# Corner stage with channels on partitions: tokens transposed on TensorE, overlapping views for the products, scan by channel

## The chip, the cores and the metric

The kernel runs on one core of one Trainium2 chip. The metric is device time in microseconds of one execution: the median of the timed runs of the whole program. A profiled execution gives the trace, from which every duration below comes. Differences of less than half a per cent or so are within what repeated runs of this kernel show.

## The reference, cut to what matters

The input is one image `x` of 256 x 256 tokens with 128 channels. Layer 0 is an attention along the rows of the image; layer 1 is a gated circular convolution with 7 x 7 kernels per channel, followed by a scan of eight steps and a projection:

```python
x = x + _L0_conv_ref(_gn(x), ...)              # attention, layer 0
xn = _gn(x)                                    # group norm, 32 groups of 4 channels, over the whole image
gate_A = sigmoid(circular_conv(gA, xn)); gate_B = sigmoid(circular_conv(gB, xn))
a_t = ifft(broadcast(fft(A_kernel))) * gate_A  # the 7 x 7 kernel itself, around token (0, 0), 0 elsewhere
b_t = circular_conv(B_kernel, xn) * gate_B
log_z = -softplus(-a_t); log_coeffs = -softplus(a_t)
log_values = log_z + log(softplus(b_t) + 1e-6) # the same values in each of the T = 8 steps
h = exp(heinsen_scan_log(log_coeffs, log_values)[-1])
out = x + h @ W_out + b_out
```

`a_t` is zero except at the 49 tokens within three rows and three columns of token (0, 0), counted around the image's edges. Wherever it is zero the scan has a closed form with one constant factor. The 49 tokens are the corner; a stage of its own computes them exactly.

## The kernel before, in words

The program is a row of stages, each a block of five engine programs, with a barrier of all engines between one and the next: setup, statistics, layer norm, attention over the 256 rows, corner, convolution, output. Attention writes the result of layer 0 to DRAM twice: as rows (`x1`, in the trace `x_rows`) and cut into blocks with a margin (`x1h`, in the trace `x_halo`), which the convolution reads. On GpSimd it sums up the deviations and squares in `acc`, from which layer 1's group norm follows.

`corner_stage` does four things. (1) It finishes the group norm: VectorE folds `acc`, TensorE averages over partitions, ScalarE takes the root, and VectorE spreads `gn_a`, `mean0` and `xscale`, which the convolution needs as well. (2) It computes three 7 x 7 convolutions at the 49 corner tokens, which read 13 x 13 tokens around token (0, 0). (3) It runs the gates and the scan on the 49 tokens in logarithm-free form, projects them with `w2` and leaves the 49 finished rows in `corner`, which the output stage stores last. (4) SyncE copies the first and last eight rows of `x1h` into its margins (two DMAs from DRAM to DRAM, 4 x 4 x 16384 floats each), which must be there before the convolution starts.

Before the change the corner tokens lie on partitions (49 of 128). Four DMAs gather the 13 x 13 square into a DRAM scratch (`square`, in the trace `corner_square`); seven DMAs with overlapping windows load from it, for each token, its 49 neighbours with 128 channels, `co_patch`, 6272 floats on each of 49 partitions; the three kernels are broadcast to 49 partitions, `co_kern`, of the same size. VectorE normalises the patch in two passes, multiplies it by each kernel and reduces over the 49 taps with a stride of 128 floats. The scan then runs on tiles of 49 partitions x 128 channels, and TensorE transposes the result ahead of the projection.

The order on each engine is as written in the code. `Chain.step` makes VectorE wait for its own instruction just issued; `Chain.link` only counts it. A DMA's completion adds 16 to its semaphore. ScalarE's function tables are loaded where a function needs another table.

## Time and profile before

| What | us |
|---|---|
| median of three timed runs | 3801.49 |
| lowest and highest of them | 3783.63, 3802.2 |
| the profiled execution, its own time | 3794.79 |
| span of its trace | 3792.7 |
| TensorE busy in the span | 2936.9 |
| VectorE busy in the span | 2563.5 |
| ScalarE busy in the span | 2191.5 |
| GpSimd busy in the span | 1844.4 |

The profiled execution's time is 2.1 us more than its span, which runs from its first to its last instruction in the trace. Busy times of engines overlap, and as shares of the whole span they are means over stages with different limits; what a change in one stage is worth is read from that stage's own rows. In the rows further down PE is TensorE, PEld its weight load, DVE VectorE, ACT ScalarE, POOL GpSimd and SP SyncE; SPq is SyncE issuing a DMA. L998 is line 998 of the kernel before.

### The profile page before, as it was taken

What the parts mean: (1) busy time and instruction counts of PE and PEld (TensorE: products, weight loads), DVE (VectorE), ACT (ScalarE), POOL (GpSimd) and SP (SyncE); (2) the same over time, 40 slices, a digit from 0 to 9 for tenths busy, and PEclk for the clock granted to TensorE, in tenths of its full rate; (3) what the DMA queues carried; (4) which work ended last, traced back from release to release, by engine and by line L of the source; (5) the groups of instructions that cost most, each with busy time, mean ns of one, the idle gap of its engine ahead of it and who ended that gap; (6) DMA issues with size and microseconds to landing.
All of it is one profiled execution on the core that took longest, in us unless ns stands there. A gap on an engine that the chain in (4) does not pass through costs nothing. (4 is left out here: it accounts for less than half of the span.)

```text
span 3792.7 us, 100190 instructions
## 1 busy us (share of the span) xinstructions
PE 2936.9 (77%) x28695; PEld 2557.8 (67%) x28695; DVE 2563.5 (68%) x8195; ACT 2191.5 (58%) x5951; POOL 1844.4 (49%) x1899
## 2 busy tenths in 40 slices
PE   0266767999999999999999999307989898935565
PEld 0266666777777777777777777206989898934554
DVE  6899996888888888888888888485545454412222
ACT  0133333888888888888888888303555555522222
POOL 0377773444444444444444444226656665303444
PEclk9999999999999999999999999758999999968899
DMA  7344442333333333333333333328484848356654
GB/s 291 142 149 146 141 138 78 71 76 77 77 77 76 77 76 77 77 77 77 76 76 76 77 76 78 100 55 151 123 158 134 167 134 159 95 218 247 247 191 183
DMA packets 660342, 457.27 MB, mean 121 GB/s; under 512 B 312231, under 2 KB 591034, under 8 KB 652843
## 3 DMA queue, kind: packets, MB, share of 16 engines
q1 hardware_dynamic: 644062, 354.44, 36.9%
q10 hardware_dynamic: 16128, 100.67, 6.9%
q8 instruction: 112, 1.84, 0.2%
q14 instruction: 40, 0.33, 0.0%
HBM read 271.28 MB, written 170.15 MB: 116 GB/s over the span
## 5 line engine op out<-in xcount | busy, mean ns | idle before, releaser
L843 ACT ACTIVATE at_p<-at_p,at_top 128x256 f32<-128x256 f32 x2048 | 1018.3, 499 | 257.1 <-DVE at_top L756 226.5
L756 DVE CUSTOM_DVE_ANT_0 at_p<-at_s,nbias 128x256 f32<-128x256 f32 x2048 | 751.4, 414 | 276.4 <-issue 147.7
L1193 PE MATMUL cv_cp<-cv_tk,cv_xc 128*128 128x96 f16 (+1 forms) x4608 | 691.5, 259 | 114.9 <-issue 55.5
L1193 PEld LDWEIGHTS cv_cp<-cv_tk,cv_xc 128*128 128x128 f16 x4608 | 549.4, 157 | 117.9 <-issue 110.0
L1193 PE MATMUL cv_cp<-cv_tk,cv_xl 128*128 128x36 f16 (+1 forms) x4608 | 622.5, 220 | 5.1 <-issue 5.1
L886 POOL TENSOR_TENSOR at_rb<-at_rec,half 128x256 f32<-128x256 f32 x256 | 158.4, 619 | 895.4 <-DVE at_rec L771 895.4
L1193 PEld LDWEIGHTS cv_cp<-cv_tk,cv_xl 128*128 128x128 f16 x4608 | 564.9, 154 | 9.2 <-issue 6.3
L676 PE MATMUL at_ptp<-ident,at_p 128*128 128x128 f32 x4096 | 531.5, 273 | 1.9 <-ACT at_pt L851 1.3
L676 PEld LDWEIGHTS at_ptp<-ident,at_p 128*128 128x128 f32 x4096 | 470.7, 141 | 29.4 <-ACT at_p L843 2.6
L1169 POOL TENSOR_TENSOR cv_raw<-cv_raw,mean 128x1024 f32<-128x1024 f32 x80 | 244.6, 3058 | 356.9 <-DMA cv_raw<-x_halo 356.9
L843 ACT ACTIVATION_READ_ACCUMULATOR at_p<-at_p,at_top 128x1 f32 x2048 | 385.7, 188 | 0.0
L661 PE MATMUL at_s<-at_qk 32*128 32x256 f32 x4096 | 293.3, 398 | 85.4 <-ACT at_gate L835 84.4
L765 DVE COPY at_pt<-at_ptp 128x512 f32<-128x512 f32 x512 | 349.4, 682 | 0.8 <-PE at_ptp L676 0.8
L1470 DVE TENSOR_TENSOR ou_res<-ou_res,ou_op 128x512 f32<-128x512 f32 x128 | 88.1, 688 | 341.5 <-POOL ou_res L1406 337.3
L851 ACT ACTIVATE at_pt<-at_ptp 128x512 f32<-128x512 f32 x512 | 295.8, 578 | 2.0 <-PE at_ptp L676 2.0
L1406 POOL TENSOR_TENSOR ou_res<-ou_res,bout 128x512 f32<-128x512 f32 x128 | 165.0, 1289 | 259.4 <-DMA ou_res<-x_rows 259.3
L661 PEld LDWEIGHTS at_s<-at_qk 32*128 32x128 f32 x4096 | 197.9, 184 | 126.8 <-issue 125.6
L1450 ACT ACTIVATE ou_ht<-ou_tp,ou_eps 128x512 f32<-128x512 f32 x128 | 88.0, 688 | 336.1 <-PE ou_tp L1429 336.0
L689 PE MATMUL at_or<-at_pt,at_v 128*32 128x256 f32 x4096 | 274.1, 385 | 1.8 <-ACT at_pt L851 1.3
L1419 PE MATMUL ou_op<-w,ou_ht 128*128 128x128 f32 x1024 | 153.1, 296 | 143.1 <-DVE ou_res L1470 133.6
L362 PE MATMUL no_zp<-ident,no_n 128*128 128x128 f32 x512 | 125.8, 426 | 165.8 <-DVE no_n L343 165.3
L1236 ACT ACTIVATE cv_h<-cv_cp,kscale 128x512 f32<-128x512 f32 x128 | 87.4, 696 | 270.2 <-PE cv_cp L1193 269.9
(148 smaller groups left out, 6253.0 us busy)
## 6 DMA issues: line engine op xcount, KB each, us to landing
cv_raw<-x_halo SPq DMA_DIRECT2D x80, 512.0 KB, 6.1
st_x<-in_x_dram SPq DMA_DIRECT2D x8, 4096.0 KB, 12.2
no_x<-in_x_dram SPq DMA_DIRECT2D x512, 64.0 KB
zn_transposed<-no_z ACTq DMA_DIRECT2D x64, 512.0 KB, 3.2
at_znt<-zn_transposed SPq DMA_DIRECT2D x256, 128.0 KB, 2.2
at_x<-in_x_dram SPq DMA_DIRECT2D x512, 64.0 KB
x_rows<-at_x SPq DMA_DIRECT2D x512, 64.0 KB
x_halo<-at_x SPq DMA_DIRECT2D x512, 64.0 KB
```

The costliest lines, as they stand in the source:

```text
L661: last = nc.tensor.matmul(s_ps[h][:, j, :], qk[u % RING][lo:lo + DH, 0, j * P:(j + 1) * P], qk[u % RING][lo:lo + DH, 1, :], start=True, st ...
L676: last = nc.tensor.transpose(pt_ps[h % 2][:, k, j * P:(j + 1) * P], probs[s][:, h, j, k * P:(k + 1) * P], b["ident"][:, :])
L689: last = nc.tensor.matmul(or_ps[lo:lo + DH, 0, :], v[u % RING][:, k, lo:lo + DH], pt[u % 2][h][:, k, :], start=(k == 0), stop=(k == WT - 1 ...
L756: last = dve.tensor_tensor_reduce(out=probs[u % 2][:, h, j, :], in0=s_ps[h][:, j, :], in1=b["nbias"][:, j, h, :], scale=1.0, scalar=3.0e38 ...
L765: dve.tensor_copy(pt[u % 2][h][:, :, :], pt_ps[h % 2][:, :, :]).then_inc(pt_odd, 1)
L843: last = act.activation(row, row, ACT.Exp, scale=-1.0, bias=top[u % 2][:, j, h:h + 1], accum_out=tot[u % 2][:, j, h:h + 1])
L851: act.activation(pt[u % 2][h][:, :, :], pt_ps[h % 2][:, :, :], ACT.Copy).then_inc(pt_even, 1)
L886: pool.tensor_tensor(rb[u % 2][:, :, :], rec[u % 2][:, :].unsqueeze(2).to_broadcast([P, WT * HEADS, DH]), b["half"][:, :].rearrange("p (a ...
L1169: pool.tensor_tensor(flat, flat, mean, ALU.subtract).then_inc(centred, 1)
L1193: last = nc.tensor.matmul(to, blocks, taps, start=last is None, stop=(high == 1 and arow == 2 and side == 1))
L1406: pool.tensor_tensor(r[:, :, :], r[:, :, :], bcast_rows(b["bout"][:, :], QW), ALU.add).then_inc(biased, 1)
L1419: last = nc.tensor.matmul(op[i % 2][:, (QW - 1 - j) * C:(QW - j) * C], ht[i % 2][:, j * P:(j + 1) * P], b["w2"][:, :], start=True, stop=True)
```

## The change

The corner stage is turned around: channels lie on partitions (128 of 128), tokens and taps along the free dimension.

- Tokens: the 13 x 13 square is loaded straight from `x1`, 26 DMAs of six or seven tokens (13 rows, each cut at the image's edge), into `co_rows`, tokens on partitions. TensorE transposes it in two pieces into PSUM, and one VectorE instruction normalises it into `co_xh`, 128 channels x 169. The scratch `corner_square`, its four DMAs and the seven window loads are gone. `co_x1` (49 tokens) is loaded in 14 pieces instead of one.
- Kernels: two are loaded as they are (128 channels x 49 taps); of the gate kernel and of `kA`, which are given taps first, TensorE makes the transposes. The three broadcasts to 49 partitions are gone.
- Products: the 49 neighbours of seven tokens are an overlapping view of `co_xh`, so a product is 7 instructions of 343 elements for each kernel, and a reduction runs over 49 contiguous values for each of the 49 tokens.
- Mean and scale by channel: `gsum` is spread over channels (`co_byc`), and three one-column matmuls put sums and `mean0` on partitions by channel.
- Scan: on 128 x 49 instead of 49 x 128; its result is the projection's operand as it stands, so the copy, the transpose on TensorE and the copy back are gone. The sum of `co_x1` with `bout` stands ahead of the scan.
- ScalarE: one table that holds both the exponential and the logarithm is loaded by hand after the absolute value.

The halo copies stay last on SyncE, behind 44 small loads instead of 16 larger DMAs.

```diff
--- before.py
+++ after.py
     S = 2 * TAPS - 1
+    SPLIT = 9
...
+        def pb(name, shape):
+            return ctx.enter_context(nc.psum_tensor(name, shape, F32))
...
-        tot = sb("co_tot", [P, 2, G])
-        rs = sb("co_rs", [P, 4, G])
+        by_c = sb("co_byc", [P, 2, G, GC])
+        tot = sb("co_tot", [P, 2, G + 1])
+        rs = sb("co_rs", [P, 4, G + 1])
         m0 = sb("co_m0", [P, G])
-        patch = sb("co_patch", [K2, K2, C])
-        kern = [sb(f"co_kern{i}", [K2, K2, C]) for i in range(3)]
-        conv = sb("co_conv", [K2, 3, C])
-        at = sb("co_at", [K2, C])
+        mc = sb("co_mc", [C, 1])
+        rows = [sb(f"co_rows{i}", [n * S, C]) for i, n in enumerate((SPLIT, S - SPLIT))]
+        xh = sb("co_xh", [C, S, S])
+        kern = [sb(f"co_kern{i}", [C, K2]) for i in range(3)]
+        flat = [sb(f"co_flat{i}", [K2, C]) for i in range(2)]
+        prod = [sb(f"co_prod{i}", [C, TAPS, TAPS, K2]) for i in range(3)]
+        conv = sb("co_conv", [C, 3, K2])
+        at = sb("co_at", [C, K2])
         x1c = sb("co_x1", [K2, C])
-        w = [sb(f"co_w{i}", [K2, C]) for i in range(8)]
-        ht = sb("co_ht", [C, K2])
-        ps = ctx.enter_context(nc.psum_tensor("co_ps", [P, 2, G], F32))
-        tp = ctx.enter_context(nc.psum_tensor("co_tp", [C, K2], F32))
-        op = ctx.enter_context(nc.psum_tensor("co_op", [K2, C], F32))
-        halo_done, square_done, patch_in, kern_in, small_in = (sem(f"co_{x}") for x in
-                                                               ("halo", "square", "patch", "kern", "small"))
+        w = [sb(f"co_w{i}", [C, K2]) for i in range(7)]
+        ps, pc, tp, kp, op = (pb("co_ps", [P, 2, G]), pb("co_pc", [C, 3]), pb("co_tp", [C, S * S]), pb("co_kp", [C, 2, K2]),
+                              pb("co_op", [K2, C]))
+        halo_done, kern_in, flat_in, rows_in, x1_in = (sem(f"co_{x}") for x in ("halo", "kern", "flat", "rows", "x1"))
...
+        def wrapped(first, n):
+
+            return [(0, N - first, first), (first, 0, n - first)]
 
         @block.sync
         def _(sp):
-            sq = d["square"]
-            for dst, src, n in ((0, N - R - R, R + R), (R + R, 0, R + R + 1)):
-                for dst2, src2, n2 in ((0, N - R - R, R + R), (R + R, 0, R + R + 1)):
-                    sp.dma_start(sq[dst:dst + n, dst2:dst2 + n2, :], d["x1"][src:src + n, src2:src2 + n2, :])\
-                        .then_inc(square_done, 16)
-            for i in range(3):
-                sp.dma_start(kern[i][:, :, :].rearrange("p t c -> p (t c)"), d["taps"][i].rearrange("t c -> (t c)")
-                             .partition_broadcast(K2)).then_inc(kern_in, 16)
-            sp.dma_start(at[:, :], d["kA"]).then_inc(small_in, 16)
-            sp.wait_ge(square_done, 64)
-            sp.dma_start(x1c[:, :], sq[R:R + TAPS, R:R + TAPS, :]).then_inc(small_in, 16)
+            for i, name in ((1, "gB"), (2, "kB")):
+                sp.dma_start(kern[i][:, :], d[name]).then_inc(kern_in, 16)
+            sp.dma_start(flat[0][:, :], d["taps"][0]).then_inc(flat_in, 16)
+            sp.dma_start(flat[1][:, :], d["kA"]).then_inc(flat_in, 16)
+            for a in range(S):
+                to, a0 = (rows[0], a) if a < SPLIT else (rows[1], a - SPLIT)
+                for c0, w0, n in wrapped(2 * R, S):
+                    sp.dma_start(to[a0 * S + c0:a0 * S + c0 + n, :], d["x1"][(a - 2 * R) % N, w0:w0 + n, :]).then_inc(rows_in, 16)
             for a in range(TAPS):
-                rows = sq[a:a + TAPS].rearrange("t u c -> t (u c)")
-                window = bass.AP(rows.tensor, rows.offset, [[C, TAPS], [S * C, TAPS], [1, TAPS * C]])
-                sp.dma_start(patch[a * TAPS:(a + 1) * TAPS, :, :], window).then_inc(patch_in, 16)
+                for c0, w0, n in wrapped(R, TAPS):
+                    sp.dma_start(x1c[a * TAPS + c0:a * TAPS + c0 + n, :], d["x1"][(a - R) % N, w0:w0 + n, :]).then_inc(x1_in, 16)
 
             sp.dma_start(d["x1h"][:, 0:BH], d["x1h"][:, N:N + BH]).then_inc(halo_done, 16)
             sp.dma_start(d["x1h"][:, N + BH:HPAD], d["x1h"][:, BH:2 * BH]).then_inc(halo_done, 16)
...
...
             ch.step(dve.tensor_tensor(sums[:, :, :], b["acc"][:, :, 0:C], b["acc"][:, :, C:2 * C], ALU.add))
-            dve.tensor_reduce(gsum[:, :, :], sums[:, :, :].rearrange("p a (g c) -> p a g c", c=GC), AX.X, ALU.add)\
-                .then_inc(gsum_ready, 1)
+            ch.step(dve.tensor_reduce(gsum[:, :, :], sums[:, :, :].rearrange("p a (g c) -> p a g c", c=GC), AX.X, ALU.add))
+            dve.tensor_copy(by_c[:, :, :, :], gsum[:, :, :].unsqueeze(3).to_broadcast([P, 2, G, GC])).then_inc(gsum_ready, 1)
             dve.wait_ge(mean_ready, 1)
-            ch.step(dve.tensor_scalar(tot[:, :, :], ps[:, :, :], SC, None, ALU.mult))
+            ch.step(dve.tensor_scalar(tot[:, :, 0:G], ps[:, :, :], SC, None, ALU.mult))
+            ch.step(dve.tensor_scalar(tot[:, :, G], pc[:, 0:2], SC, None, ALU.mult))
             ch.step(dve.tensor_tensor(rs[:, 0, :], tot[:, 0, :], tot[:, 0, :], ALU.mult))
             ch.step(dve.tensor_tensor(rs[:, 1, :], tot[:, 1, :], rs[:, 0, :], ALU.subtract))
             dve.tensor_scalar(rs[:, 2, :], rs[:, 1, :], GN_EPS, None, ALU.add).then_inc(var_ready, 1)
 
-            ch.step(dve.tensor_tensor(m0[:, :], tot[:, 0, :], b["mean0"][:, :].rearrange("p (g c) -> p g c", c=GC)[:, :, 0],
+            ch.step(dve.tensor_tensor(m0[:, :], tot[:, 0, 0:G], b["mean0"][:, :].rearrange("p (g c) -> p g c", c=GC)[:, :, 0],
                                       ALU.add))
+            ch.step(dve.tensor_tensor(mc[:, :], tot[:, 0, G:G + 1], pc[:, 2:3], ALU.add))
...
             ch.step(dve.tensor_scalar(b["xscale"][:, :], b["gn_a"][:, :], XSCALE, None, ALU.mult))
-            dve.wait_ge(patch_in, 16 * TAPS)
-            ch.step(dve.tensor_tensor(patch[:, :, :], patch[:, :, :], bcast_rows(b["mean0"][0:K2, :], K2), ALU.subtract))
-            ch.step(dve.tensor_tensor(patch[:, :, :], patch[:, :, :], bcast_rows(b["gn_a"][0:K2, :], K2), ALU.mult))
-            dve.wait_ge(kern_in, 48)
+            dve.wait_ge(kern_ready, 1)
+            ch.step(dve.tensor_copy(kern[0][:, :], kp[:, 0, :]))
+            ch.step(dve.tensor_copy(at[:, :], kp[:, 1, :]))
+            dve.wait_ge(rows_ready, 1)
+            ch.step(dve.tensor_scalar(xh[:, :, :], tp[:, :].rearrange("c (a b) -> c a b", b=S), mc[:, 0:1],
+                                      rs[:, 0, G:G + 1], ALU.subtract, ALU.mult))
+            dve.wait_ge(kern_in, 32)
             for i in range(3):
-                ch.step(dve.tensor_tensor(kern[i][:, :, :], kern[i][:, :, :], patch[:, :, :], ALU.mult))
-                dve.tensor_reduce(conv[:, i, :], kern[i][:, :, :].rearrange("p t c -> p c t"), AX.X, ALU.add)\
+                for a in range(TAPS):
+                    row = xh[:, a:a + TAPS, :]
+                    window = bass.AP(row.tensor, row.offset, [list(row.ap[0]), [1, TAPS], [S, TAPS], [1, TAPS]])
+                    taps = kern[i][:, :].rearrange("c (t u) -> c t u", u=TAPS).unsqueeze(1).to_broadcast([C, TAPS, TAPS, TAPS])
+                    ch.link(dve.tensor_tensor(prod[i][:, a].rearrange("c b (t u) -> c b t u", u=TAPS), window, taps, ALU.mult))
+                ch.wait()
+                dve.tensor_reduce(conv[:, i, :], prod[i][:, :, :, :].rearrange("c a b k -> c (a b) k"), AX.X, ALU.add)\
                     .then_inc(conv_ready, 1)
 
             dve.wait_ge(gates, 2)
-            dve.wait_ge(small_in, 32)
+            dve.wait_ge(conv_ready, 3)
             ch.step(dve.tensor_tensor(w[2][:, :], at[:, :], w[0][:, :], ALU.mult))
             dve.tensor_tensor(w[3][:, :], conv[:, 2, :], w[1][:, :], ALU.mult).then_inc(b_ready, 1)
+            dve.wait_ge(x1_in, 2 * TAPS * 16)
+            ch.step(dve.tensor_tensor(x1c[:, :], x1c[:, :], b["bout"][0:K2, :], ALU.add))
 
             dve.wait_ge(sp_ready, 3)
             ch.step(dve.scalar_tensor_tensor(w[6][:, :], w[3][:, :], 0.0, w[6][:, :], ALU.max, ALU.add))
...
             ch.step(dve.tensor_tensor(w[6][:, :], w[6][:, :], w[4][:, :], ALU.mult))
 
             for i in range(3):
-                ch.step(dve.scalar_tensor_tensor(w[6][:, :], w[5][:, :], 1.0, w[6][:, :], ALU.add, ALU.mult))
+                last = dve.scalar_tensor_tensor(w[6][:, :], w[5][:, :], 1.0, w[6][:, :], ALU.add, ALU.mult)
                 if i < 2:
+                    ch.step(last)
                     ch.step(dve.tensor_tensor(w[5][:, :], w[5][:, :], w[5][:, :], ALU.mult))
-            ch.step(dve.tensor_copy(w[7][:, :], w[6][:, :]))
-            dve.tensor_tensor(x1c[:, :], x1c[:, :], b["bout"][0:K2, :], ALU.add).then_inc(h_ready, 1)
-            dve.wait_ge(t_done, 1)
-            dve.tensor_copy(ht[:, :], tp[:, :]).then_inc(ht_ready, 1)
+            last.then_inc(h_ready, 1)
             dve.wait_ge(o_done, 1)
             ch.step(dve.tensor_tensor(b["corner"][:, :], op[:, :], x1c[:, :], ALU.add))
...
             act.activation(w[6][:, :], w[3][:, :], ACT.Abs).then_inc(act_own, 1)
             act.wait_ge(act_own, 1)
+            act.preload_act_table_set("natural_log_exp_and_others")
             act.activation(w[6][:, :], w[6][:, :], ACT.Exp, scale=-1.0).then_inc(act_own, 1)
             act.wait_ge(act_own, 2)
             act.activation(w[6][:, :], w[6][:, :], ACT.Ln, bias=1.0).then_inc(sp_ready, 1)
 
         @block.tensor
         def _(pe):
+            pe.wait_ge(flat_in, 32)
+            for i in range(2):
+                last = nc.tensor.transpose(kp[:, i, :], flat[i][:, :], b["ident"][0:K2, 0:K2])
+            last.then_inc(kern_ready, 1)
             pe.wait_ge(gsum_ready, 1)
             nc.tensor.matmul(ps[:, :, :].rearrange("p a g -> p (a g)"), b["mean_w"][:, :],
-                             gsum[:, :, :].rearrange("p a g -> p (a g)"), start=True, stop=True).then_inc(mean_ready, 1)
+                             gsum[:, :, :].rearrange("p a g -> p (a g)"), start=True, stop=True)
+            for i, of in enumerate((by_c[:, 0].rearrange("p g c -> p (g c)"), by_c[:, 1].rearrange("p g c -> p (g c)"),
+                                    b["mean0"][:, :])):
+                last = nc.tensor.matmul(pc[:, i:i + 1], of, b["mean_w"][:, 0:1], start=True, stop=True)
+            last.then_inc(mean_ready, 1)
+            pe.wait_ge(rows_in, 2 * S * 16)
+            for i, (r0, n) in enumerate(((0, SPLIT), (SPLIT, S - SPLIT))):
+                last = nc.tensor.transpose(tp[:, r0 * S:(r0 + n) * S], rows[i][:, :], b["ident"][0:n * S, 0:n * S])
+            last.then_inc(rows_ready, 1)
             pe.wait_ge(h_ready, 1)
-            nc.tensor.transpose(tp[:, :], w[7][:, :], b["ident"][0:K2, 0:K2]).then_inc(t_done, 1)
-            pe.wait_ge(ht_ready, 1)
-            nc.tensor.matmul(op[:, :], ht[:, :], b["w2"][:, :], start=True, stop=True).then_inc(o_done, 1)
+            nc.tensor.matmul(op[:, :], w[6][:, :], b["w2"][:, :], start=True, stop=True).then_inc(o_done, 1)
```

On SyncE, the corner stage's whole queue before; `co_kern` are the broadcast kernels and `co_patch` the windows.

```order
L955 DMA corner_square<-x_rows 6x768
L955 DMA corner_square<-x_rows 6x896
L955 DMA corner_square<-x_rows 7x768
L955 DMA corner_square<-x_rows 7x896
L958 DMA co_kern<-in_taps_dram 49x6272 x3
L960 DMA co_at<-in_kA_dram 49x128
L962 DMA co_x<-corner_square 49x1x128 [waits co_square]
L966 DMA co_patch<-corner_square 7x7x896 x7
L968 DMA x_halo<-x_halo 4x4x16384
L969 DMA x_halo<-x_halo 4x4x16384
L920 UNCONDITIONAL_BRANCH [waits co_halo]
```

And now; the pair of L969 stands 13 times and the pair of L972 seven times.

```order
L963 DMA co_kern<-in_gB_dram 128x49
L963 DMA co_kern<-in_kB_dram 128x49
L964 DMA co_flat<-in_taps_dram 49x128
L965 DMA co_flat<-in_kA_dram 49x128
L969 DMA co_rows<-x_rows 6x128
L969 DMA co_rows<-x_rows 7x128
...
L972 DMA co_x<-x_rows 3x128
L972 DMA co_x<-x_rows 4x128
...
L974 DMA x_halo<-x_halo 4x4x16384
L975 DMA x_halo<-x_halo 4x4x16384
L921 UNCONDITIONAL_BRANCH [waits co_halo]
```

The halo copies have moved behind 44 issues of a few KB each, none of which waits; before, 16 issues stood ahead of them, one with a wait.

On VectorE, from the end of the statistics to the gates, before:

```order
L992 TENSOR_SCALAR xscale<-gn_a 128x128 [waits co_chain]
L994 TENSOR_TENSOR co_patch<-co_patch,mean 49x6272 [waits co_patch,co_chain]
L995 TENSOR_TENSOR co_patch<-co_patch,gn_a 49x6272 [waits co_chain]
L998 TENSOR_TENSOR co_kern<-co_kern,co_patch 49x6272 [waits co_kern,co_chain]
L999 TENSOR_REDUCE co_conv<-co_kern 49x128 [waits co_chain]
...
L1004 TENSOR_TENSOR co_w<-co_at,co_w 49x128 [waits co_small,co_gates]
```

And now, the same stretch (`co_kp` and `co_tp` are what TensorE transposed, kernels and tokens):

```order
L1000 TENSOR_SCALAR xscale<-gn_a 128x128 [waits co_chain]
L1002 COPY co_kern<-co_kp 128x49 [waits co_kernr,co_chain]
L1003 COPY co_at<-co_kp 128x49 [waits co_chain]
L1005 TENSOR_SCALAR co_xh<-co_tp,co_mc,co_rs 128x169 [waits co_rowsr,co_chain]
L1013 TENSOR_TENSOR co_prod<-co_xh,co_kern 128x343 [waits co_kern,co_chain]
L1013 TENSOR_TENSOR co_prod<-co_xh,co_kern 128x343 x6
L1015 TENSOR_REDUCE co_conv<-co_prod 128x49 [waits co_chain]
...
L1020 TENSOR_TENSOR co_w<-co_at,co_w 128x49 [waits co_convr,co_gates]
```

The wait for DMA landings (`co_patch`) is replaced by one for TensorE (`co_rowsr`), and eight long instructions by one short one, 21 short products and three reductions.

## Rows read from the trace of the kernel before

**Rows 1.** Windows by stage: us, engines' busy time (instructions), granted TensorE clock, DMA share, GB/s.

```profile
480.00:2415.00 1935.00, 1788.96 (x16902) 1441.88 (x16903) 1572.77 (x6365) 1560.19 (x5222) 957.07 (x1375) 1.00 0.33 79
2415.00:2560.00 145.00, 1.45 (x5) 0.68 (x5) 90.54 (x38) 10.32 (x16) 24.32 (x10) 0.50 0.28 81
2600.00:3400.00 800.00, 684.66 (x9058) 677.99 (x9056) 381.97 (x263) 403.92 (x362) 420.36 (x143) 0.93 0.61 148
```

**Rows 2.** Timeline: start us, us, engine, line, out<-in, times [idle before <-releaser].

```profile
2413.78 3.05 SPq L955 DMA_DIRECT2D corner_square<-x_rows  x4
2454.58 6.68 DVE L994 TENSOR_TENSOR co_patch<-co_patch,mean 49x6272 f32<-49x6272 f32 x1 [36.69 <-DMA co_patch<-corner_square]
2519.75 0.27 DVE L1004 TENSOR_TENSOR co_w<-co_at,co_w 49x128 f32<-49x128 f32 x1
2528.76 0.28 DVE L1021 TENSOR_TENSOR corner<-co_op,co_x 49x128 f32<-49x128 f32 x1 [0.76 <-PE co_op L1047]
2529.73 19.88 SPq L1113 DMA_DIRECT2D cv_raw<-x_halo  x7
2581.47 0.64 PE L1193 MATMUL cv_cp<-cv_tk,cv_xc 128*128 128x256 f16 x2 [52.75 <-DMA cv_xl<-cv_xc]
```

**Rows 3.** VectorE's groups by form: shapes xcount | busy us, mean ns | idle before.

```profile
L999 DVE TENSOR_REDUCE co_conv<-co_kern 49x128 f32<-49x6272 f32 x3 | 31.8, 10609 | 0.1
L998 DVE TENSOR_TENSOR co_kern<-co_kern,co_patch 49x6272 f32<-49x6272 f32 x3 | 20.0, 6677 | 0.0
L975 DVE TENSOR_TENSOR co_sums<-acc 128x256 f32<-128x256 f32 x1 | 0.4, 424 | 4.4 <-PEq L515 4.4
L976 DVE TENSOR_REDUCE co_gsum<-co_sums 128x64 f32<-128x256 f32 x1 | 0.4, 420 | 0.0
```

**Rows 4.** Timeline of VectorE in the statistics stage.

```profile
55.84 6.31 DVE L225 BATCH_NORM_STATS2 st_st<-st_x 128x256 f32 x19 [2.00 <-DMA st_x<-in_x_dram]
```

**Rows 5.** Timeline of SyncE's DMA issues at the start, in the corner stage, at the end.

```profile
0.74 0.42 SPq L122 DMA_DIRECT2D su_raw<-in_gB_dram  x1
1.22 0.42 SPq L122 DMA_DIRECT2D su_raw<-in_kB_dram  x1
2418.07 0.30 SPq L960 DMA_DIRECT2D co_at<-in_kA_dram  x1
2418.42 0.83 SPq L962 DMA_DIRECT2D co_x<-corner_square  x1
2419.29 14.21 SPq L966 DMA_DIRECT2D co_patch<-corner_square  x7
3787.00 4.40 SPq L1395 DMA_DIRECT2D out_dram<-corner  x14
```

**Rows 6.** Lines L122 and L966 alone: issue to landing; issues, ns min/median/max.

```profile
DMA to landing us min/median/max: 1.8/2.0/2.2
...
L966 SPq DMA_DIRECT2D co_patch<-corner_square x7: 293/305/7101, 2419.3 to 2426.4; - x7
```

**Rows 7.** Timeline of the corner stage's tail.

```profile
2520.38 0.31 ACT L1031 ACTIVATE co_w<-co_w 49x128 f32<-49x128 f32 x1 [17.45 <-DVE co_w L1005]
2521.10 1.28 ACT L1035 ACT_TABLE_LOAD   x1
2522.72 1.28 ACT L1037 ACT_TABLE_LOAD   x1
2524.36 0.28 DVE L1008 SCALAR_TENSOR_TENSOR co_w<-co_w 49x128 f32<-49x128 f32 x1 [4.02 <-ACT co_w L1037]
2528.06 0.66 PE L1047 MATMUL co_op<-w,co_ht 128*49 128x128 f32 x2 [0.30 <-DVE co_ht L1019]
```

**Rows 8.** Windows of 2 us, columns as in rows 1.

```profile
2456.00:2458.00 2.00, 0.00 (x0) 0.00 (x0) 2.00 (x1) 0.00 (x0) 0.00 (x0) 0.50 0.23 98
2460.00:2462.00 2.00, 0.00 (x0) 0.00 (x0) 1.97 (x2) 0.00 (x0) 0.00 (x0) 0.50 0.30 131
2530.00:2532.00 2.00, 0.00 (x0) 0.00 (x0) 1.32 (x1) 0.00 (x0) 0.00 (x0) 0.50 0.47 99
```

7 lines of the change are left out of this document (3 added, 4 removed).

## The prediction, made before the changed kernel had run

> **What bounds the kernel now.** I read the stages first, by windows over the whole span. Attention keeps TensorE busy 1789 of 1935 us and the convolution keeps it busy 685 of 800 us; the corner stage and the start of the convolution between them (2415 to 2560 us) hold 1.45 us of TensorE work in 145 us [rows 1]. Then the timeline of that gap. The stage's first instruction on SyncE is the DMA issue at 2413.78; VectorE ends the stage at 2528.76 + 0.28 = 2529.04; a barrier of all engines follows and SyncE issues the first load of the convolution at 2529.73, 0.69 us later; TensorE begins at 2581.47 [rows 2]. Nothing of the next stage can start before the barrier, so the stage's length counts in full: 2529.73 - 2413.78 = 115.95 us.
>
> What fills it is VectorE. It stands idle for 36.69 us, from 2417.89 to 2454.58, until the seven `co_patch` loads have landed; then it works without a gap to 2519.8, and a short tail of ScalarE, VectorE and TensorE runs to 2529.04 [rows 2, 7]. The work is two passes over the patch and three products of 6272 elements per partition, about 6.68 us each, and three reductions at 10.61 us [rows 2, 3].
>
> **Price of a VectorE element.** 6272 elements take 6.677 us and 256 take 0.424 [rows 3], so an element costs (6677 - 424)/(6272 - 256) = 1.04 ns and the fixed part is 0.16 us. An instruction that does not wait for the one ahead hides part of that: 19 statistics of 256 elements took 6.31 us [rows 4], so (6.31 - 0.42)/18 = 0.327 us apart, which is 256 x 1.04 ns plus 0.06. A reduction over contiguous groups costs the same as a product (0.420 for 256); the one over stride C costs 10.609/6272 = 1.69 ns an element [rows 3].
>
> **The change, front end: when the tokens are there.** SyncE now issues four small loads, 26 row loads, 14 loads of `co_x1`, then the two halo copies. Prices: 0.48 us for a load on 128 partitions (0.74 to 1.22), 0.35 for one on 49 (2418.07 to the next at 2418.42: 0.30 and the gap), and 4.40/14 = 0.314 for stores of three and four rows at the kernel's end, which are the nearest kin of loads of six and seven [rows 5]. The first row load leaves at 2413.78 + 0.95 + 0.70 = 2415.43, the 26th at 2415.43 + 25 x 0.314 = 2423.3, and it lands 2.0 us later (small loads took 1.8 to 2.2) [rows 6]: 2425.3. The two ends of an issue are 0.31 and 0.83 us (2418.42 for `co_x`, which holds a wait too) [rows 5]; I take 0.314, whose shape is nearest.
>
> Meanwhile the statistics run. TensorE first waits for `flat_in` (two transposes, nothing else is queued behind but the mean), so the mean's matmul goes out near 2415.1 + 2.0 + 0.5 = 2417.6 instead of 2414.8. Three one-column matmuls come after it, and VectorE has three more small steps; with about 1.5 us for the three matmuls (each two weight loads) and 0.25 a step, the chain that ended at 2417.89 ends near 2423. That is 2 us ahead of the rows, so it costs nothing; if the rows were on time earlier, these 2 us would be the next thing late.
>
> After the rows: two transposes of 117 and 52 columns. Two instructions of 128 columns took 0.66 [rows 7] at the granted clock of 0.50 (1.2 GHz) that TensorE has all through this gap, after attention ended [rows 1]; with own weight loads 0.7 to 1.3, I take 0.9. `co_xh` out of PSUM: 0.16 + 169 x 1.04 ns and two scalar operands, 0.4. Products start at 2426.6.
>
> **Middle.** 21 products of 343 elements do not wait for each other: 0.357 + 0.06 = 0.42 us each. Three reductions of 2401 contiguous elements: 0.16 + 2.50 = 2.66. Per kernel 7 x 0.42 + 2.66 + 0.04 = 5.64 us, 16.9 for the three, where 65.2 us stood (2519.8 - 2454.6). The trace has no product whose operand steps through overlapping runs of seven. Lower bound: the contiguous price. Upper bound: elements at twice the price and reductions at 1.69 ns, 21 x 0.357 + 3 x 2401 x 0.65 ns = 7.5 + 4.7 = 12.2 us more. I take the lower, because strides of the bn_stats operand (runs of four, stride C) did not raise its 1.04 ns [rows 4]. End of reductions: 2443.5.
>
> **Tail.** Two products of 49 elements, 0.45 us. ScalarE from 2520.38 to the 2524.36 of its reader took 3.98, of it two table loads of 1.28 [rows 7]; one goes, and five activations on 49 instead of 128 elements give some 0.3: 2.4. Eight dependent VectorE steps at 0.16 + 0.05 + 0.03 = 0.24 are 1.9. The transposed copy and its TensorE step go; the last matmul and sum stay at 0.06 + 0.66 + 0.04 + 0.28 = 1.05 [rows 7]. VectorE ends at 2443.5 + 0.45 + 2.4 + 1.9 + 1.05 = 2449.3. The sum with `bout` moves ahead of the scan, into ScalarE's 2.4 us, where it costs nothing; without that cover it would be 0.3.
>
> **The copy behind it.** The two halo copies are issued last, at 2415.43 + 40 x 0.314 = 2428.0. Once alone (2456 to 2462) they show a DMA share of 0.23 to 0.30 and 98 to 131 GB/s [rows 8], about four of sixteen engines. Together they are 2 x 4 x 4 x 16384 x 4 bytes = 2.10 MB; at a mean near 109 GB/s that is 19.3 us. The convolution's first loads, issued at 2529.73, show a share of 0.47 between 2530 and 2532 [rows 8], so bytes move about 1.4 us after an issue, and the halo lands near 2428.0 + 1.4 + 19.3 = 2448.7, 0.6 us ahead of VectorE. SyncE waits for it before the barrier: it is a floor, so making VectorE faster by more than 0.6 us would give nothing.
>
> The Trainium skill (DMA: Bandwidth & Descriptors, "Why a DMA increments its semaphore by 16 and not by 1") lets a copy run on the largest number up to 16 that divides the slowest dimension of both sides; the halo's is 4, so four engines however idle the rest are. The trace's share agrees; by an estimate, sixteen engines would land it some 14 us sooner, and the forecast, which VectorE sets, would not move.
>
> **The sum.** The stage ends at 2449.3 + 0.69 = 2450.0 instead of 2529.73: 79.7 us less. Against the profiled execution's own 3794.79 that is 3715.1. The three timed runs have a median of 3801.49 and go from 3783.63 to 3802.2, so this execution stands 6.7 us below the median: from there it would be 3721.8. I say 3718, between. About 0.5% (19 us), as wide as the runs' own spread, is what a measurement here can tell from no change.
>
> **Rivals.**
> 1. The window operand is dear on VectorE. For it: no row shows such an operand, and the strided reduction shows a price that a layout can add. Against: strided statistics at the plain price. It gives 12.2 us back: 3727.
> 2. Every small load costs SyncE 0.83 us, as `co_x` did. Then the halo is issued at 2415.43 + 40 x 0.83 = 2448.6, lands at 2469.3, and the convolution starts at 2470.0: 59.7 us saved, 3735. Against: the 14 stores at 0.314.
> 3. Small loads go one at a time, each as long as it takes to land, 2.0 us [rows 6]; the seven patch issues averaged 14.21/7 = 2.03 [rows 5], which speaks for it. 44 x 2.0 = 88 us, halo issued at 2501.8, landed 2522.5, convolution at 2523.2: 6.5 us saved, 3788, no change that can be told. Against: the 14 stores went out in 4.40 us, where one after the other they would take 28.
>  The Trainium skill's rule for this side (same page, the section on measured HBM to SBUF transfers) says to batch transfers to 1 MiB and that those under 64 KB are ruled by descriptors; these are 3 and 3.5 KB. The trace agrees that each is poor in bytes, but what counts here is 44 issues on one queue.
> 4. Slower: SyncE's queue stalls. One patch issue took 7.10 us where the median was 0.305 [rows 6]. Each such stall among the 40 small loads pushes the halo by 6.8 us. Saved are 79.7, so it turns at 12 stalls; 15 of them give +102 us, 3817. For it: stalls exist in this stage. Against: the loads ahead of that stall carried 25 KB a row over 49 rows three times, these carry seven rows of 512 bytes.
> 5. The change shortens the stage, but later stages give it back: the DRAM scratch `corner_square` goes, `x1_halo` may lie elsewhere, and its loads may run otherwise. No row speaks for it; a tenth more on the first load's 5 us at each start would be nothing, so I price it at half the gain, 3755.
>
> **Chances.** Forecast 0.70; dear windows 0.13; dear issues 0.08; given back 0.04; one at a time 0.03; stalls 0.02. Faster by over 0.5%: the first four less a little, 0.94; within 0.5%: 0.04; slower: 0.02. The range: the floor set by the halo, 3714, on the lowest of the timed runs (11.2 below the profiled one) is 3703; the dear windows at 3727 on the highest (7.4 above) is 3735, and part of the dear issues takes it to 3738. So 3702 to 3738.
>
> **What would show it.** SyncE: the second halo copy issued near 2429, no small load over 0.5 us. VectorE: first product near 2426.6, its wait ended by TensorE's transposes and these by DMA; products at about 0.5 us each and 0.42 apart; reductions 2.66. One table load between Abs and the logarithm. The first `cv_raw` load near 2450, and everything after it as long as now. Wrong would be: products above 0.6 us (rival 1); rows landed after 2430 (2, 3, 4); the last wait of the stage on the halo by more than 2 us, which would mean that the copy, not VectorE, has become the stage.

## The result, and the profile after

| What | before | after |
|---|---|---|
| median of the timed runs, us | 3798.97 | 3699.11 |
| lowest and highest, us | 3783.63, 3802.2 | 3696.18, 3703.48 |
| profiled execution, its own time and span, us | 3794.79, 3792.7 | 3696.89, 3695.1 |

The ratio is 0.9749, with an interval of 0.9723 to 0.9775. Faster was forecast, by 79.7 us of the profiled execution; it became 97.9 us, and the median lies 2.9 us below the low end of the range.

The timeline of the corner stage after the change, from the four engines that work in it (columns as in [rows 2]):

```profile
2413.55 0.36 SPq L963 DMA_DIRECT2D co_kern<-in_gB_dram  x1
2415.14 8.74 SPq L969 DMA_DIRECT2D co_rows<-x_rows  x26
2423.92 4.68 SPq L972 DMA_DIRECT2D co_x<-x_rows  x14
2428.66 0.76 SPq L974 DMA_DIRECT2D x_halo<-x_halo  x1
2429.46 0.66 SPq L975 DMA_DIRECT2D x_halo<-x_halo  x1
...
2421.63 0.21 DVE L1003 COPY co_at<-co_kp 128x49 f32<-128x49 f32 x1
2425.02 0.73 PE L1071 MATMUL co_tp<-ident,co_rows 117*128 117x117 f32 x2 [6.32 <-DMA co_rows<-x_rows]
2425.87 0.45 DVE L1005 TENSOR_SCALAR co_xh<-co_tp,co_mc,co_rs 128x169 f32<-128x169 f32 x1 [4.03 <-PE co_tp L1071]
2426.36 3.07 DVE L1013 TENSOR_TENSOR co_prod<-co_xh,co_kern 128x343 f32<-128x343 f32 x7
2429.46 2.65 DVE L1015 TENSOR_REDUCE co_conv<-co_prod 128x49 f32<-128x2401 f32 x1
...
2440.79 2.65 DVE L1015 TENSOR_REDUCE co_conv<-co_prod 128x49 f32<-128x2401 f32 x1
2444.57 1.28 ACT L1051 ACT_TABLE_LOAD   x1
2446.49 0.21 DVE L1026 SCALAR_TENSOR_TENSOR co_w<-co_w 128x49 f32<-128x49 f32 x1 [2.29 <-ACT co_w L1054]
2449.16 0.28 DVE L1037 TENSOR_TENSOR corner<-co_op,co_x 49x128 f32<-49x128 f32 x1 [0.76 <-PE co_op L1074]
...
2452.42 0.93 SPq L1140 DMA_DIRECT2D cv_raw<-x_halo  x2
2503.40 0.64 PE L1220 MATMUL cv_cp<-cv_tk,cv_xc 128*128 128x256 f16 x2 [54.28 <-DMA cv_xl<-cv_xc]
```

The 36.69 us of idle time on VectorE [rows 2] have become 4.03, and the three 10.61 us reductions [rows 3] are three of 2.65. VectorE ends at 2449.16 + 0.28 = 2449.44. But the next stage's first load is not issued 0.69 us later, as it was before [rows 2], but 2.98 us later: the stage ends with the halo copy. The waits of SyncE (who waited for whom, at which line: us in all, times, longest) say so:

```profile
SPq L921 <- DMA x_halo<-x_halo: 21.7, 1, 21.7
```

From the first load of the stage to the first of the next one it is 2452.42 - 2413.55 = 38.87 us instead of 115.95: 77.1 us shorter.

That leaves about 20 us. They lie in the convolution, whose code was not touched: from its first matmul to its last it took 760.2 us before and 740.8 after. The view of the convolution's matmuls tells it, by start of the first and last and by what TensorE's idle time ahead of them ended with. Before:

```profile
L1193 PE MATMUL cv_cp<-cv_tk,cv_xc x4608: 212/244/436, 2581.5 to 3341.6; 128*128 128x256 f16 x128, 128*128 128x96 f16 x64
...
  issue: 60.6, 15
  DMA cv_xl<-cv_xc: 52.7, 1
```

After:

```profile
L1220 PE MATMUL cv_cp<-cv_tk,cv_xc x4608: 210/244/436, 2503.4 to 3244.1; 128*128 128x256 f16 x128, 128*128 128x96 f16 x64
...
  DMA cv_xl<-cv_xc: 73.2, 4
  issue: 25.9, 10
```

A matmul takes as long as before (median 244 ns). What shrank are pauses in which TensorE waited for nothing that the profile shows ("issue"). TensorE's program in this stage is a loop of two turns inside a loop of four chunks. A turn is straight code for two strips of 576 matmuls, 1152 matmuls with as many weight loads. The pauses stand above all where the program jumps back: after a chunk's second strip (the inner loop; "second turn" from here on) and after its fourth ("chunk end"). After the first strip ("first turn") no jump stands, and after the third no kernel pauses. Two of before, a second turn and a chunk end, in the timeline of TensorE:

```profile
2681.29 0.65 PE L1193 MATMUL cv_cp<-cv_tk,cv_xc 128*128 128x256 f16 x2 [5.92 <-issue]
...
2777.29 0.65 PE L1193 MATMUL cv_cp<-cv_tk,cv_xc 128*128 128x256 f16 x2 [10.10 <-issue]
```

The same two of after:

```profile
2601.95 0.64 PE L1220 MATMUL cv_cp<-cv_tk,cv_xc 128*128 128x256 f16 x2 [2.87 <-issue]
...
2693.56 0.65 PE L1220 MATMUL cv_cp<-cv_tk,cv_xc 128*128 128x256 f16 x2 [5.53 <-DMA cv_xl<-cv_xc]
```

The second pause is now so short that a load ends it last, which is why part of the idle time has moved to the DMA line. Measured from the start of one matmul to the start of the next, the second turns of the four chunks went from 24.4 to 13.3 us in all, the three chunk ends from 29.4 to 19.5, the first turns from 7.2 to 10.9: 17.3 of the 19.4 us. The rest of the span is as before: 0.8 us less from the first load to the first matmul, 0.1 us less after the last.

These 19.4 us are those of one pair of traces, and 760.2 is the longest of before's kind: of all kernels below, three traces with the loop in its old place took 755.6 us in the mean, six with the loop where the change put it 737.5.

One more row of the page differs, in its list of DMA queues (packets, MB, share). Before:

```profile
q8 instruction: 112, 1.84, 0.2%
```

After:

```profile
q8 instruction: 105, 1.72, 0.2%
```

So a packet of this queue is 1.84 MB / 112 = 16.4 KB of instructions, and seven fewer were fetched although the program has 67 instructions more in the trace. All seven are missing from the convolution: the same row for its stretch alone, before (2581.47 to 3341.85) and after (2503.4 to 3244.4):

```profile
q8 instruction: 94, 1.54, 0.9%
q8 instruction: 87, 1.43, 0.9%
```

### The profile page after: what moved, and what is told of

Read it like the earlier page. It is cut to its first block and busy times, and to the rows that moved or that the text cites. A ratio compares the mean times of both kernels' runs of the same rounds, so it can differ in the third digit from the quotient of the medians.

```text
span 3695.1 us, 100257 instructions
## 1 busy us (share of the span) xinstructions
PE 2942.1 (80%) x28704; PEld 2563.5 (69%) x28704; DVE 2528.2 (68%) x8215; ACT 2190.3 (59%) x5950; POOL 1845.8 (50%) x1899
## 5 line engine op out<-in xcount | busy, mean ns | idle before, releaser
L1446 PEld LDWEIGHTS ou_op<-w,ou_ht 128*128 128x128 f32 x1024 | 134.5, 205 | 161.9 <-ACT ou_ht L1477 111.5
```

The costliest lines, as they stand in the source:

```text
L1446: last = nc.tensor.matmul(op[i % 2][:, (QW - 1 - j) * C:(QW - j) * C], ht[i % 2][:, j * P:(j + 1) * P], b["w2"][:, :], start=True, stop=True)
```

## The experiments

Two questions. Does the halo copy end the stage (**COPY**), or something on VectorE? And why is untouched code 19 us faster? Theories for this: **PLACE**, the DRAM scratch is gone and what the convolution reads lies elsewhere; **STREAM**, the change put 18 more instructions of TensorE (9 matmuls, 9 weight loads) ahead of its loop, so that the loop lies elsewhere in the blocks in which instructions are fetched; **SYNC**, the same on SyncE, whose queue got longer; **IDLE**, the engines and DMA queues come to the convolution after a shorter idle time.

**Before, without the scratch.** The scratch lies in a tensor that the convolution writes later.

```diff
-        "square": nc.dram_tensor("corner_square", (2 * TAPS - 1, 2 * TAPS - 1, C), F32).ap(),
...
+    d["square"] = bass.AP(d["h"].tensor, d["h"].offset, [[S * C, S], [C, S], [1, C]])
```

> The kernel before, whose 13 x 13 square lies in the first part of the DRAM tensor `hidden`, which nothing uses until the convolution, so that no scratch tensor of its own stands between `x1_rows` and `x1_halo`; nothing else differs. Open is where some 20 us of the measured gain came from: in the two traces the corner stage became 77 us shorter and the convolution, whose code did not change, about 19 us. Theory PLACE (the scratch moved `x1_halo` in DRAM, and the convolution's loads run slower there): the convolution, from its first matmul to its last, takes 741 us as in the changed kernel instead of 760, and the kernel 3780 us, a ratio of 0.995. Theory SCATTER (single executions of either kernel differ by that much in the convolution, and one trace of each shows no more): a ratio of 1.000 with an interval of about 0.3%, a convolution anywhere from 740 to 760 us. Theory START (the way in which the convolution begins after the new stage makes it shorter): a convolution of 760 us and a ratio of 1.000.

Measured: 3798.6 us, ratio to before 0.9992 (0.9973 to 1.0012); second turns pause 5.9 to 6.3 us as before. PLACE falls.

**After, with the scratch declared again** and one small copy into it behind the halo's.

```diff
+            sp.dma_start(d["square"][0], d["x1"][0, 0:S, :]).then_inc(halo_done, 16)
...
+        "square": nc.dram_tensor("corner_square", (2 * TAPS - 1, 2 * TAPS - 1, C), F32).ap(),
```

> The changed kernel, with the DRAM scratch declared again in its old place ahead of `x1_halo` and one DMA of 13 tokens into it behind the halo copies; nothing reads it. The corner stage should stay at 39 us (the convolution's first load near 2452.4, at most 2.5 us later if the extra DMA lands after the halo copies). PLACE: the convolution takes 760 us again, the kernel 3717, a ratio of 0.979 to the kernel before. SCATTER: a ratio of 0.975 to 0.980, a convolution anywhere from 740 to 760 us, differing between this trace and others of the same layout. START: 741 us and 3699, a ratio of 0.974 to 0.975.

Measured: 3701.7 us, ratio 0.975 (0.9729 to 0.9771), and second turns of 2.8 to 4.1 us. The same from the other side.

**The halo copies on 16 rows.** The same bytes, seen with 16 instead of 4 in the slowest dimension.

```diff
-            sp.dma_start(d["x1h"][:, 0:BH], d["x1h"][:, N:N + BH]).then_inc(halo_done, 16)
-            sp.dma_start(d["x1h"][:, N + BH:HPAD], d["x1h"][:, BH:2 * BH]).then_inc(halo_done, 16)
+            def spread(first):
+                return d["x1h"][:, first:first + BH].rearrange("q r (k m) b c -> (r k) q (m b c)", k=2)
+            sp.dma_start(spread(0), spread(N)).then_inc(halo_done, 16)
+            sp.dma_start(spread(N + BH), spread(BH)).then_inc(halo_done, 16)
```

> The changed kernel, with the two halo copies written so that their slowest dimension is 16 instead of 4 (pieces of 4096 floats); the same bytes go to the same places. Theory COPY (the changed stage ends when the halo has landed, 2.3 us after VectorE's last instruction at 2449.44, and the copy is long because a quarter of the DMA engines carries it): the DMA share while it runs goes from 0.30 to about 1, it lands near 2437, and the convolution's first load is issued at 2449.44 + 0.7 = 2450.1 instead of 2452.42, 2.3 us earlier; the kernel's time moves by less than can be told. Theory DRAM (the copy is bound by DRAM to DRAM traffic, whatever the engines): the share rises, but the bytes per us stay near 110 GB/s and the first load stays at 2452.4. Theory VECTOR (the extra 2.3 us are the barrier or VectorE's drain): 2452.4 also where the copy lands early.

The windows of this kernel (columns as in [rows 1]):

```profile
2431.00:2438.40 7.40, 0.00 (x0) 0.00 (x0) 7.33 (x10) 0.24 (x1) 0.00 (x0) 0.50 0.81 283
2434.00:2436.00 2.00, 0.00 (x0) 0.00 (x0) 2.00 (x6) 0.12 (x1) 0.00 (x0) 0.50 1.02 385
2438.00:2440.00 2.00, 0.00 (x0) 0.00 (x0) 2.00 (x3) 0.25 (x1) 0.00 (x0) 0.50 0.00 0
```

Windows of the changed kernel as it is, for comparison:

```profile
2430.10:2450.60 20.50, 0.66 (x2) 0.24 (x2) 15.84 (x29) 2.77 (x8) 0.00 (x0) 0.50 0.25 103
2448.00:2450.00 2.00, 0.66 (x2) 0.24 (x2) 0.65 (x3) 0.00 (x0) 0.00 (x0) 0.50 0.23 98
2450.00:2452.00 2.00, 0.00 (x0) 0.00 (x0) 0.00 (x0) 0.00 (x0) 0.00 (x0) 0.50 0.01 4
```

And the timeline of this kernel:

```profile
2415.16 0.36 SPq L963 DMA_DIRECT2D co_kern<-in_gB_dram  x1
...
2450.88 0.28 DVE L1040 TENSOR_TENSOR corner<-co_op,co_x 49x128 f32<-49x128 f32 x1 [0.75 <-PE co_op L1077]
...
2451.88 2.47 SPq L1143 DMA_DIRECT2D cv_raw<-x_halo  x5
```

The copy's bytes are through by 2438.4 instead of near 2450.6, which from the stage's start is 13.8 us sooner (the prediction's estimate was 14); the first load follows VectorE's end by 0.72 us, and the stage is 36.72 us instead of 38.87: 2.15 less, where the 2.3 us between VectorE and the copy were to be had. COPY is shown. The whole kernel took 3691.9 us, ratio to before 0.973 (0.9704 to 0.9756): the best of all that were run, but its interval overlaps that of the change alone, since 2 us are 0.06%. By the Trainium skill (DMA: Bandwidth & Descriptors, "Why a DMA increments its semaphore by 16 and not by 1") a copy runs on the largest number of engines up to 16 that divides the slowest dimension of both sides. The trace agrees: a mean share of 0.25 with 4 rows, of 0.81 with 16.

**Every product twice**, into spare tiles too, which measures the product over the overlapping view.

```diff
...
-                    ch.link(dve.tensor_tensor(prod[i][:, a]..., window, taps, ALU.mult))
+                    for p in (twin, prod):
+                        ch.link(dve.tensor_tensor(p[i][:, a]..., window, taps, ALU.mult))
```

> The changed kernel, with every product of a window and a kernel computed a second time into a tile that nothing reads: 21 more VectorE instructions of 343 elements. COPY: VectorE's last instruction moves from 2449.4 by 21 x 0.425 = 8.9 us to 2458.4, and the convolution's first load from 2452.4 to 2459.1, that is by 6.7 us and not 8.9, since the halo covers the first 2.3 us. If VectorE alone set the stage's end, the load would move by 8.9 us to 2461.3. Per product 0.425 us apart and 0.51 long, no dearer for the overlapping view; if views were dear when more of them stand in a row, above 0.6.

```profile
2427.81 0.52 DVE L1015 TENSOR_TENSOR co_twin<-co_xh,co_kern 128x343 f32<-128x343 f32 x1
2428.24 0.51 DVE L1015 TENSOR_TENSOR co_prod<-co_xh,co_kern 128x343 f32<-128x343 f32 x1
...
2454.30 0.28 DVE L1025 TENSOR_TENSOR co_x<-co_x,bout 49x128 f32<-49x128 f32 x1
```

These rows of its timeline show starts 0.43 us apart, the price that the prediction had worked out from contiguous elements. VectorE ended 9.1 us later after the stage's start, and the stage grew by only 6.86 us (38.87 to 45.73): the difference is the cover that the halo copy had given. One run took 3705.7 us.

**Before, with 9 more transposes on TensorE** (18 instructions) in the corner stage, of no use.

```diff
...
+            for i in range(9):
+                nc.tensor.transpose(spare[:, i, :], b["ident"][0:K2, 0:K2], b["ident"][0:K2, 0:K2])
```

> The kernel before, with nine transposes of 49 x 49 on TensorE inside the corner stage, behind the mean's matmul, where TensorE waits for 112 us anyway; their result is not read. That puts TensorE's later instructions as far back in its stream as the changed kernel does (9 more matmuls and 9 more weight loads: 28704 of each in place of 28695). Open is why the convolution, whose code did not change, takes 753 and 760 us in the two traces with the old corner stage and 735 to 741 in the four with the new one. TensorE's pauses lie at its loop's turns alone: at the second turn of each chunk 5.9 to 6.3 us in both old ones, 2.8 to 4.6 in all new ones, and at the chunk's end 9 to 10 against 4 to 9. Theory STREAM (the length of a pause at a turn follows from where the loop lies in TensorE's instruction stream): the second turn pauses 3 to 4 us here, the convolution takes 735 to 745 us, the kernel 3779, a ratio of 0.995. Theory SYNC (SyncE's stream, 34 instructions longer, or its loads make the difference) and theory IDLE (TensorE stood idle for 165 us ahead of the convolution before, 86 after): 6 us at the second turn, 753 to 760 us, a ratio of 1.000.

The added work and the two pauses, in its timeline:

```profile
2418.72 0.98 PE L1046 MATMUL co_spare<-ident 49*49 49x49 f32 x9
...
2687.29 0.65 PE L1196 MATMUL cv_cp<-cv_tk,cv_xc 128*128 128x256 f16 x2 [3.19 <-issue]
...
2777.80 0.65 PE L1196 MATMUL cv_cp<-cv_tk,cv_xc 128*128 128x256 f16 x2 [4.96 <-DMA cv_xl<-cv_xc]
```

More work made the kernel faster: 3783.3 us over ten runs, ratio 0.9963 (0.9944 to 0.9982). The convolution took 740.5 us and the second turns 3.1 to 3.4, as after the change. STREAM stands.

**After, with 119 more transposes** (238 instructions, 18 short of 256).

```diff
...
+            for i in range(119):
+                nc.tensor.transpose(spare[i // 60][:, i % 60, :], b["ident"][0:8, 0:8], b["ident"][0:8, 0:8])
```

> The changed kernel, with 119 transposes of 8 x 8 on TensorE behind the tokens' transposes, where TensorE waits for VectorE for 22.7 us; their result is not read. They move the convolution's loop by 238 instructions. The corner stage keeps its length if they take less than that wait (at 0.1 us each 12 us). STREAM: the pauses at the turns change; if they repeat every 256 instructions, this loop lies as in the kernel before (18 + 238 = 256) and the second turn pauses 6 us again, the convolution takes 753 to 760 us and the kernel about 3716, a ratio of 0.979; if they do not repeat, some other length. SYNC and IDLE: second turn 3 to 4 us, 735 to 741 us, a ratio of 0.974.

```profile
2608.03 0.65 PE L1223 MATMUL cv_cp<-cv_tk,cv_xc 128*128 128x256 f16 x2 [6.01 <-issue]
```

That is the pause after the second turn again as it was before the change. 3733.0 us, ratio 0.9811 (0.9767 to 0.9855). The convolution took 773.4 us, more than expected, because chunk ends took 18.4, 21.7 and 11.0 us; why so much is open.

**Before, with 34 more loads on SyncE.**

```diff
...
+            for i in range(34):
+                sp.dma_start(spare[:, i, :], d["x1"][i, 0:TAPS, :]).then_inc(halo_done, 16)
```

> The kernel before, with 34 loads of seven tokens behind the halo copies on SyncE, into a tile that nothing reads; they land long before VectorE is through with the stage. That lengthens SyncE's stream by as many instructions as the changed kernel does. SYNC: TensorE's second turn pauses 3 to 4 us, the convolution takes 735 to 745 us, a ratio of 0.995. STREAM and IDLE: 6 us, 753 to 760 us, a ratio of 1.000.

3796.3 us, ratio 1.0001 (0.9976 to 1.0026), second turns 6.1 to 6.9. SYNC falls.

**After, with the old length of the stage**: 27 useless reductions on VectorE.

```diff
...
+                if i == 2:
+                    for j in range(27):
+                        dve.tensor_reduce(spare[:, j, :], prod[j % 3]..., AX.X, ALU.add)
```

> The changed kernel, with 27 more reductions of 2401 elements on VectorE ahead of the scan's last step (their result is not read), 27 x 2.59 = 70 us, so that the corner stage is again about 109 us long and TensorE stands idle for as long as before. IDLE: the second turn pauses 6 us and the convolution takes 753 to 760 us, the kernel 3787. STREAM and SYNC: 3 to 4 us, 735 to 741 us, and the kernel 3697 + 70 - 2.3 = 3765.

The convolution's first load left at 2523.04, near where it did before (2529.73 [rows 2]), and the convolution still took 732.5 us with second turns of 3.3 to 3.7. One run, 3760.2 us. IDLE falls.

**The halo on 16 rows, and 32, 64, 96 or 128 transposes more.** These settle whether the pauses go by a position that repeats, or by the length of the stream. The edit is that of the 119, with `range(32)` and so on.

> The halo copies on 16 rows, and 32 transposes of 8x8 (64 instructions of TensorE) behind the tokens' transposes. STREAM (the pause at a turn goes by where the loop lies in blocks of 256 instructions): 64 of 256 further on, the second turns pause 3 us or 6 us, one level and not between; with the levels measured so far at +0 (3 us) and at +238, which is 18 short of a block (6 us), I take 3 us here: convolution 730 to 745 us, time 3690 to 3700. LONGER (every instruction ahead of the loop lengthens the pauses; +238 gave 3 us more a turn and some 10 a chunk end): 0.8 us more a turn, convolution 745, time 3702. The stage itself: VectorE is ahead of TensorE's added 1 us, nothing.

> 64 transposes (128 instructions). STREAM: half a block on, one of the two levels; no reason for which, 735 or 755 us of convolution, time 3692 or 3712. LONGER: 1.6 us more a turn, convolution 753, time 3711.

> 96 transposes (192 instructions). STREAM: one of the two levels; if the step lies between here and +238 convolution 735 and time 3692, else 755 and 3712. LONGER: 2.4 us more a turn, convolution 763, time 3720: by LONGER the three kernels of this call stand in order, by STREAM they need not.

> 128 transposes (256 instructions of TensorE, one whole block). STREAM: the loop lies in its block as in the kernel without them, so the second turns pause 3 us again although 18 fewer made them 6: convolution 735 to 752 us, time 3692 to 3702. LONGER, or any rule by which the pauses go up past some length of the stream: 6 us or more as at +238, convolution 765 to 775, time 3725.

The pauses of all kernels, from the start of one matmul to the start of the next, ordered by how many instructions of TensorE stand ahead of the loop, counted from the changed kernel; the last two columns are packets of the queue "q8 instruction", in the whole kernel and in the convolution alone:

| kernel | instructions | second turns, mean us | chunk ends, mean us | convolution us | packets | packets in the convolution |
|---|---|---|---|---|---|---|
| before | -18 | 6.1 | 9.8 | 760.2 | 112 | 94 |
| before, no scratch | -18 | 6.1 | 9.5 | 753.3 | 112 | 94 |
| before, 34 loads | -18 | 6.4 | 10.2 | 753.2 | 112 | 94 |
| before, 9 transposes | 0 | 3.3 | 8.0 | 740.5 | 105 | 86 |
| after | 0 | 3.3 | 6.5 | 740.8 | 105 | 87 |
| after, scratch | 0 | 3.3 | 8.0 | 736.4 | 105 | 86 |
| after, old length | 0 | 3.4 | 5.7 | 732.5 | 105 | 87 |
| after, products twice | 0 | 3.7 | 6.1 | 740.0 | 105 | 87 |
| halo on 16 | 0 | 3.0 | 6.4 | 734.5 | 105 | 87 |
| halo on 16, 32 more | +64 | 3.2 | 6.6 | 745.7 | 105 | 86 |
| halo on 16, 64 more | +128 | 3.1 | 6.1 | 744.3 | 106 | 86 |
| halo on 16, 96 more | +192 | 3.2 | 9.9 | 752.4 | 115 | 86 |
| after, 119 more | +238 | 6.3 | 17.0 | 773.4 | 113 | 94 |
| halo on 16, 128 more | +256 | 3.3 | 8.4 | 741.0 | 106 | 87 |

The mean of the second turns has two levels, 3.0 to 3.7 and 6.1 to 6.4 us, and no value between; at +256 it is 3.3 again, one row of the timeline of this kernel:

```profile
2598.02 0.65 PE L1226 MATMUL cv_cp<-cv_tk,cv_xc 128*128 128x256 f16 x2 [3.23 <-issue]
```

So a stream longer by 18 instructions than that of +238 pauses half as long: LONGER falls, and a period of 256 fits all fourteen kernels. The convolution's length alone would not have told the theories apart: STREAM expected 735 us with second turns of 3 us and 755 with 6, and +128 and +192, both with 3, took 744.3 and 752.4. The chunk ends vary more, 5.7 to 8.0 us in the mean at 0 and 8.4 at +256; 9.9 at +192 lies above these, in one trace. Three of its rows:

```profile
2601.66 0.47 PE L1226 MATMUL cv_cp<-cv_tk,cv_xc 128*128 128x256 f16 x2 [2.71 <-issue]
...
2699.76 0.65 PE L1226 MATMUL cv_cp<-cv_tk,cv_xc 128*128 128x256 f16 x2 [10.97 <-issue]
2708.99 0.32 PE L1226 MATMUL cv_cp<-cv_tk,cv_xc 128*128 128x96 f16 x2 [6.61 <-issue]
```

The third row shows where the blocks lie. In every kernel TensorE also pauses now and then in straight code, early in the convolution above all. Windows from its first matmul to the first such pause's end, and on to the next one's (us, busy time and count of matmuls, granted clock, DMA share, GB/s), before:

```profile
2581.46:2593.46 12.00, 11.06 (x127) 0.76 1.24 116
2593.46:2605.58 12.12, 9.57 (x127) 1.00 1.24 118
```

After:

```profile
2503.39:2515.39 12.00, 10.11 (x118) 0.78 1.25 114
2515.39:2526.81 11.42, 10.27 (x127) 0.86 1.25 116
```

The pauses stand 127 matmuls apart, which with their weight loads are 254 instructions; the other two of 256 may be waits, which these counts leave out. The change brought the first one 9 matmuls nearer, the 18 instructions put ahead of the loop, and at +192 the pause of 6.61 us stands 22 matmuls behind the chunk end, 118 - 96.

And the packets lie in the pauses. The row "q8 instruction" for the second turn above, before (2675 to 2681.29) and after (2598.5 to 2601.95):

```profile
q8 instruction: 2, 0.03, 2.4%
q8 instruction: 1, 0.02, 2.1%
```

So it is at the second turns of all fourteen kernels: the four with 6 us fetch two packets, one after the other, before TensorE goes on, the ten with 3 us fetch one. (At four of the 56 turns one packet more starts up to 1.2 us ahead of the pause or together with the first.)

The times of the four, 3699.9, 3698.3, 3701.5 and 3698.5 us, with ratios of 0.9724, 0.9721, 0.9726 and 0.9747 to before, can't be told from the halo on 16 rows without them (0.973); none is better. The profiled execution of +192 took 3709.9 us, the longest of its four, so its 752 us may be on the high side.

## Why the prediction held up to VectorE's end, and the two steps that failed

**The front end** held: the first row load left at 2415.14 (forecast 2415.43), and an issue took 8.74/26 = 0.336 us (0.314). No issue stood out, as this line shows (ns min/median/max):

```profile
L969 SPq DMA_DIRECT2D co_rows<-x_rows x26: 295/295/302, 2415.1 to 2423.6; - x26
```

So the dear issues (0.83), one load at a time (2.0) and the stalls (7.1 us) did not come. Over 25 issues 0.336 instead of 0.314 is 0.55 us more, which landings of 1.4 instead of 2.0 us made up for, by luck. TensorE had the rows at 2425.02 (2425.3); the statistics had ended at 2421.84 (2423), off the path as forecast. Products began at 2426.36 (2426.6).

**The middle and the tail** held: products 0.43 apart (0.42), reductions 2.65 (2.66), the last one's end at 2443.44 (2443.5), one table load, VectorE's end at 2449.44 (2449.3). The dear windows fell; the products done twice measured it.

**The copy behind it** was the first step that failed. It was to land at 2448.7, 0.6 us ahead of VectorE. It landed near 2452.42 - 0.69 = 2451.7, 2.3 us behind it, and the stage was the copy. Of the 3.0 us, 0.66 are the issue, at 2428.66 instead of 2428.0. The other 2.3 lie between issue and landing, 23.1 us against 1.4 + 19.3 = 20.7, in two parts. A window counts a packet's bytes where the packet starts, so the 98 GB/s from 2448 to 2450 are three packets of 64 KB, none of which starts after 2448.2. By their share of 0.23 each lasts about 2.4 us, an estimate, so the bytes end near 2450.6 and took 20.5 us instead of 19.3. Some 1.1 us more lie between the last bytes and the end of SyncE's wait, a term that the prediction had put at nothing. The prediction had named this as its failure ("the last wait of the stage on the halo by more than 2 us"). It cost 2.6 us of the 79.7 (77.1 measured).

**The sum** was the second step that failed, and the larger one: "everything after it as long as now". I let the code of the convolution stand for its time. The only rival that looked past the stage, the gain given back later, had the wrong place (the scratch), the wrong sign and a price, half the gain, that came from no row. The runs show in its stead that TensorE's loop moved by 18 instructions and its pauses fell by 17 us. Together: 3715.1 forecast from the profiled execution, + 2.6 for the copy, - 19.4 for the convolution, - 1.4 for the small rest (0.8 and 0.1 above, 0.2 from an earlier start of the stage, 0.3 outside the span) gives 3696.9, as measured. That the median lies only 2.9 us outside the range is no merit of its terms: the low end allowed for the spread of the runs, and nothing in it stood for the convolution.

Shown is that the pauses go by the loop's place in the stream, and, by the packets that lie in them, that TensorE waits there for its instructions: one packet makes 3 us, two in turn make 6. The Trainium skill (Runtime: NRT & Kernel Launch, "Instruction fetch mechanics") says that an engine's instruction memory is refilled in blocks of 16 KiB, 256 instructions, and that a jump to a block outside the window must fetch it first. The trace agrees in the packet size of 16.4 KB, in the period of 256 and in the packets at the jumps. The 115 packets of +192 are no exception: 86 of them lie in the convolution, as few as at any 3 us kernel, and 16 behind it, where the others have 6 or 7.

Not shown is why the old place needs two packets. The likeliest reading is that the block's border lay just ahead of the loop's first matmul, since the first pause came a full 127 matmuls later, so that the waits at the loop's head lay in the block before and a jump back needed both. Why the chunk ends took up to 21.7 us at +238 stays open.

## What to carry to other kernels

When a stage shrinks severalfold, price every copy that used to hide under it from issue to the end of its wait, not to its last bytes: here a copy of 2.1 MB on four of sixteen engines became the stage's end. Where a loop in a later stage jumps back with pauses marked "issue", an edit ahead of it moves those pauses although the loop's code is the same; put that into the range, some 20 us of 3700 here. Instruction packets inside a pause tell it from the trace alone, and a few useless instructions ahead of the loop test it in one run.
